# Pair 0's mixing weights and the application's first four steps in the last slots of the stage of K and Q

### What is the reference?

```python
def _L1_conv_ref(x, Wk, bk, Wq, bq, Wv, bv, Wr, br, head_count):
    k = jax.nn.relu(_conv1x1(x, Wk, bk).reshape(B, head_count, hk, N))
    q = jax.nn.relu(_conv1x1(x, Wq, bq).reshape(B, head_count, hk, N))
    v = _conv1x1(x, Wv, bv).reshape(B, head_count, hv, N)
    context = jnp.einsum('bhkn,bhvn->bhkv', k, v)
    attended = jnp.einsum('bhkv,bhkn->bhvn', context, q)
    return _conv1x1(attended.reshape(B, Cv, H, W), Wr, br)
...
x = x + _L0_conv_ref(_ln_c(x), ...)          # first block
t = t + _L0_ffn_ref(_ln_t(t), ...)
x = x + _L1_conv_ref(_ln_c(x), ...)          # second block: the change is here
t = t + _L1_ffn_ref(_ln_t(t), ...)           # batch norm of t W^T, then a recurrence over tokens
```

### What was edited?

The two blocks `linear_context` and `linear_apply` become two classes whose parts are called from within the block of `experts`, after the stage of K and Q on each engine. `LinearContext` does its work once for pair 0 and once for pairs 1 to 3. Pair 0's stands in the slots 8 to 5 from the end of the stage of K and Q. `LinearApply` runs its slots -7 to -4, four of them, in the last four slots of that stage, and the others after it. The sums of pairs 1 and 2, and of pair 3, stand in the slots 3 and 1 from the end, and the rest of these pairs' chain beside the application's slots -2 to 0. The application takes its buffers over from the stage of K and Q, other PSUM banks, and one bank for the chain.

```diff
@@ steps
     for s in range(SIDES * last, NCH):
+        if between:
+            between(s)
         step(*divmod(s, SIDES))
@@ class LinearAttention
+    def run_tensor(self, pe):
+        ctx, app = self.context, self.apply
+
+        def ahead(s):
+            if s == NCH - 7:
+                ctx.turn(pe, FIRST_PAIR)
+            elif s == NCH - 6:
+                ctx.product(pe, FIRST_PAIR)
+            elif s == NCH - 5:
+                ctx.mixed(pe, FIRST_PAIR)
+
+        def behind(s):
+            app.begin(app.tensor, pe, s)
+
+        def ahead_of_apply(s):
+            if s == -2:
+                ctx.turn(pe, OTHER_PAIRS)
+            elif s == -1:
+                ctx.product(pe, OTHER_PAIRS)
+            elif s == 0:
+                ctx.mixed(pe, OTHER_PAIRS)
+        steps(pe, 6, lambda k, u: self.tensor(pe, k, u), ahead, behind, start=0)
+        steps(pe, 8, lambda k, u: app.tensor(pe, k, u), ahead_of_apply, start=-3)
...
+    def run_vector(self, dve):
+        ctx, app = self.context, self.apply
+
+        def behind(s):
+            if s == NCH - 8:
+                ctx.sums(dve, FIRST_PAIR, 1)
+                ctx.parts(dve, FIRST_PAIR)
+            elif s == NCH - 7:
+                ctx.turned_back(dve, FIRST_PAIR)
+            elif s == NCH - 6:
+                ctx.heads(dve, FIRST_PAIR)
+            elif s == NCH - 5:
+                ctx.mix_out(dve, FIRST_PAIR)
+            elif s == NCH - 3:
+                ctx.sums(dve, (1, 3), 3)
+            elif s == NCH - 1:
+                ctx.sums(dve, (3, 4), 4)
+                ctx.parts(dve, OTHER_PAIRS)
+            app.begin(app.vector, dve, s)
+
+        def behind_apply(s):
+            if s == -2:
+                ctx.turned_back(dve, OTHER_PAIRS)
+            elif s == -1:
+                ctx.heads(dve, OTHER_PAIRS)
+            elif s == 0:
+                ctx.mix_out(dve, OTHER_PAIRS)
+        steps(dve, 6, lambda k, u: self.vector(dve, k, u), behind=behind, start=0)
+        steps(dve, 8, lambda k, u: app.vector(dve, k, u), behind=behind_apply, start=-3)
...
+class LinearContext:
...
+    def sums(self, dve, pairs, chunks):
+        dve.wait_ge(self.a1.kxs, PER * chunks)
+        v = self.r.kx.rearrange("p (a j c) -> p a c j", j=PER, c=self.D)[:, pairs[0]:pairs[1], :, :]
+        self.link(dve, self.nc.vector.tensor_reduce(self.by_pair(self.sum, pairs, self.D), v, AX.X, ALU.add))
...
+    def turn(self, pe, pairs):
+        pe.wait_ge(self.s.d, self.done(pairs, 3))
+        for a in range(*pairs):
+            at = (a - pairs[0]) * P
+            mm = self.nc.tensor.transpose(self.bank[0:C, at:at + P], self.kx[:, a * C:(a + 1) * C], self.m.w("I"))
+        mm.then_inc(self.s.tp, 1)
...
+class LinearApply:
...
+        self.zP, self.xsP, self.wxP = [m.PS[5], m.PS[3]], m.PS[6], [m.PS[2], m.PS[4]]
...
+    def begin(self, part, eng, s):
+
+        if s >= NCH - 4:
+            part(eng, *divmod(s - NCH - 3, SIDES))
...
+        i, two, _, _ = chunk(k, u, 7)
+        if live(i):
+            if isinstance(i, int) and i in (0, PER):
+                self.a1.context.wait_mix(act, OTHER_PAIRS if i else FIRST_PAIR)
+            nc.scalar.activation(self.mixw[two], m.work[:, cols(pair_of(k, u, 7)[0], P)], ACT.Copy,
+                                 scale=m.w("one")).then_inc(s.mw, 1)
@@ experts, TensorE (the other engines likewise)
-            steps(pe, 6, lambda k, u: second.tensor(pe, k, u), start=0)
+            second.run_tensor(pe)
@@ build
         experts(nc, m, r, x)
-        linear_context(nc, m, r)
-        linear_apply(nc, m, r)
         batch_norm_factors(nc, m, r)
```

More of the change, by code:

```diff
@@ L485, in __init__ @@
         self.norm = turn_norm(nc, m, self.s, self.side, m.w("eps6"))
+        self.context = LinearContext(nc, m, out, self.s)
+        self.apply = LinearApply(nc, m, out, self)
     def begin(self, part, eng, s):
@@ new lines, in run_scalar, with run_gpsimd @@
+    def run_scalar(self, act):
+        app = self.apply
+        steps(act, 6, lambda k, u: self.scalar(act, k, u), behind=lambda s: app.begin(app.scalar, act, s), start=0)
+        steps(act, 8, lambda k, u: app.scalar(act, k, u), start=-3)
+    def run_gpsimd(self, pool):
+        app = self.apply
+        def behind(s):
+            if s == NCH - 8:
+                self.context.zeros(pool)
+            app.begin(app.gpsimd, pool, s)
+        steps(pool, 6, lambda k, u: self.gpsimd(pool, k, u), behind=behind, start=0)
+        steps(pool, 8, lambda k, u: app.gpsimd(pool, k, u), start=-3)
@@ L492, in load, with run_sync @@
+    def run_sync(self, sp):
+        for i in range(2, NCH):
+            self.load(sp, *divmod(i, SIDES))
+        self.apply.sync(sp)
     def load(self, sp, k, u):
@@ L603, in vector, with __init__, done, by_pair @@
                                     m.w("BK1").unsqueeze(1).to_broadcast([P, T, P]), ALU.add).then_inc(s.kb, 1)
+FIRST_PAIR, OTHER_PAIRS = (0, 1), (1, PAIRS)
+class LinearContext:
+    def __init__(self, nc, m, r, a1):
+        self.nc, self.m, self.r, self.a1 = nc, m, r, a1
+        self.s = m.sems("c1", "zero", "d", "tp", "ctx", "mix")
+        self.D = C + 1
+        self.sum, self.kx = r.cut(PAIRS * self.D), r.cut(PAIRS * C)
+        self.back, self.head, self.diag = [r.cut(PAIRS * n) for n in (P, P, C)]
+        self.mix = m.work[:, 0:PAIRS * P]
+        self.bank = m.PS[7]
+        self.link = chain(self.s.d)
+    def done(self, pairs, n):
+        return n if pairs == FIRST_PAIR else 9 + 1 + n
+    def by_pair(self, ap, pairs, width, q=slice(0, P)):
+        return ap[q, pairs[0] * width:pairs[1] * width].rearrange("p (a c) -> p a c", c=width)
+    def in_bank(self, pairs, width, q=slice(0, P)):
+        return self.bank[q, 0:(pairs[1] - pairs[0]) * width]
+    def zeros(self, pool):
+        self.nc.gpsimd.memset(self.head, 0.0).then_inc(self.s.zero, 1)
+    def sums(self, dve, pairs, chunks):
+        dve.wait_ge(self.a1.kxs, PER * chunks)
+        v = self.r.kx.rearrange("p (a j c) -> p a c j", j=PER, c=self.D)[:, pairs[0]:pairs[1], :, :]
+        self.link(dve, self.nc.vector.tensor_reduce(self.by_pair(self.sum, pairs, self.D), v, AX.X, ALU.add))
+    def parts(self, dve, pairs):
+        n = pairs[1] - pairs[0]
+        for h in range(2):
+            q = slice(h * C, (h + 1) * C)
+            self.link(dve, self.nc.vector.tensor_copy(self.by_pair(self.kx, pairs, C, q),
+                                                      self.by_pair(self.sum, pairs, self.D, q)[:, :, 1 - h:1 - h + C]))
+        for h in range(2):
+            q = slice(h * C, (h + 1) * C)
+            self.link(dve, self.nc.vector.tensor_tensor(
+                self.by_pair(self.diag, pairs, C, q), self.m.w("I2")[q, :].unsqueeze(1).to_broadcast([C, n, C]),
+                self.by_pair(self.sum, pairs, self.D, q)[:, :, h * C:h * C + 1].to_broadcast([C, n, C]), ALU.mult))
+    def turn(self, pe, pairs):
[4 more added lines that the diff above has]
+        mm.then_inc(self.s.tp, 1)
+    def turned_back(self, dve, pairs):
+        dve.wait_ge(self.s.tp, 1 + pairs[0])
+        up = slice(0, C)
+        self.link(dve, self.nc.vector.tensor_copy(self.back[up, pairs[0] * P:pairs[1] * P], self.in_bank(pairs, P, up)))
+    def product(self, pe, pairs):
+        pe.wait_ge(self.s.d, self.done(pairs, 6))
+        for h in range(2):
+            q = slice(h * C, (h + 1) * C)
+            self.nc.tensor.matmul(self.in_bank(pairs, C, q), self.m.w("WV1")[0:C, 0:C],
+                                  self.by_pair(self.back, pairs, P, slice(0, C))[:, :, h * C:(h + 1) * C], start=True,
+                                  stop=False, skip_group_check=True)
+        self.nc.tensor.matmul(self.in_bank(pairs, C), self.m.w("BV1"), self.diag[:, pairs[0] * C:pairs[1] * C],
+                              start=False, stop=True, skip_group_check=True).then_inc(self.s.ctx, 1)
+    def heads(self, dve, pairs):
+        n = pairs[1] - pairs[0]
+        dve.wait_ge(self.s.zero, 1)
+        dve.wait_ge(self.s.ctx, 1 + pairs[0])
+        for h in range(2):
+            q = slice(h * C, (h + 1) * C)
+            self.link(dve, self.nc.vector.tensor_tensor(
+                self.by_pair(self.head, pairs, P, q)[:, :, h * C:(h + 1) * C],
+                self.in_bank(pairs, C, q).rearrange("p (a c) -> p a c", c=C),
+                self.m.w("HEAD")[q, :].unsqueeze(1).to_broadcast([C, n, C]), ALU.mult))
+    def mixed(self, pe, pairs):
+        pe.wait_ge(self.s.d, self.done(pairs, 8))
+        for a in range(*pairs):
+            at = (a - pairs[0]) * P
+            mm = self.nc.tensor.matmul(self.bank[:, at:at + P], self.head[:, a * P:(a + 1) * P], self.m.w("WR1"),
+                                       start=True, stop=True)
+        mm.then_inc(self.s.mix, 1)
+    def mix_out(self, dve, pairs):
+        dve.wait_ge(self.s.mix, 1 + pairs[0])
+        self.link(dve, self.nc.vector.tensor_copy(self.mix[:, pairs[0] * P:pairs[1] * P], self.in_bank(pairs, P)))
+    def wait_mix(self, eng, pairs):
```

(171 more changed lines are left out.)

### What does the profiler show before the change?

The page is one execution under the profiler, slowest core; times in us unless marked ns, Lnnn a source line. Parts: engine busy times, 40 slices in busy tenths (PEclk is TensorE's granted clock), DMA queues, the critical chain, the costliest instruction groups (busy, mean ns, idle before and its releaser), DMA issues. The chain is left out here.

```text
span 791.6 us, 17233 instructions
## 1 busy us (share of the span) xinstructions
PE 686.8 (87%) x4148; PEld 397.8 (50%) x4176; DVE 646.4 (82%) x1898; ACT 472.5 (60%) x1040; POOL 449.4 (57%) x903
## 2 busy tenths in 40 slices
PE   5999999488599989999999889999986999968970
PEld 3666665224443443444433335777753455536860
DVE  4999997599778788788788777777755999978997
ACT  2666665027778778778776224666651565647980
POOL 3555553525477777677777575665530666650570
PEclk9999999599699999999999999999996999998995
DMA  5222220003444453454343321212201444420019
GB/s 178 81 67 66 69 65 1 28 1 106 133 126 137 112 134 106 133 132 131 110 130 95 97 62 53 75 73 80 80 2 63 178 185 166 179 80 1 1 55 371
DMA packets 40672, 78.00 MB, mean 99 GB/s; under 512 B 5424, under 2 KB 5552, under 8 KB 40496
## 3 DMA queue, kind: packets, MB, share of 16 engines
q1 hardware_dynamic: 40624, 77.46, 30.5%
HBM read 18.71 MB, written 16.78 MB: 45 GB/s over the span
## 5 line engine op out<-in xcount | busy, mean ns | idle before, releaser
L316 POOL TENSOR_TENSOR YA<-YA 128x512 f32<-128x512 f32 x96 | 100.1, 1042 | 110.3 <-DVE YA L303 82.9
L1168 DVE TENSOR_TENSOR YA<-PS,YA 128x512 f32<-128x512 f32 x192 | 125.3, 683 | 22.3 <-PE PS L1068 17.7
L270 DVE BATCH_NORM_STATS2 YA<-PS 128x6 f32<-128x64 f32 x768 | 109.7, 217 | 27.5 <-PE PS L262 27.5
L1088 PE MATMUL PS<-YA 128*64 128x512 f32 x512 | 123.8, 605 | 0.0
L1006 ACT ACTIVATE YA<-YA,small 64x256 f32 (+1 forms) x128 | 107.4, 839 | 4.7 <-DVE small L810 1.4
L943 POOL TENSOR_TENSOR YA<-YA 128x512 f32<-128x512 f32 x64 | 81.4, 1275 | 33.2 <-ACT YA L996 33.2
L262 PEld LDWEIGHTS PS<-W,YA 128*128 128x128 f32 x384 | 46.9, 144 | 49.6 <-issue 40.4
L262 PE MATMUL PS<-W,YA 128*128 128x128 f32 x384 | 60.0, 281 | 12.3 <-DMA YA<-x_dram 9.0
L1068 PE MATMUL PS<-YA 128*128 128x512 bf16 x171 | 62.6, 388 | 8.8 <-DVE YA L1168 3.3
L307 ACT ACTIVATE YA<-YA,W 128x8 f32<-128x8 f32 x96 | 28.5, 297 | 67.4 <-POOL YA L290 67.4
L303 DVE TENSOR_TENSOR YA<-PS,YA 128x512 f32<-128x512 f32 x96 | 65.3, 680 | 3.9 <-POOL YA L284 2.1
(11 more groups left out here) (199 smaller groups left out, 1607.9 us busy)
## 6 DMA issues: line engine op xcount, KB each, us to landing
YA<-x_dram SPq DMA_DIRECT2D x64, 256.0 KB, 2.8
X<-YA SPq DMA_DIRECT2D x64, 256.0 KB, 2.3
YA<-YA SPq DMA_DIRECT2D x128, 128.0 KB, 2.3
YA<-X SPq DMA_DIRECT2D x32, 256.0 KB, 2.3
x_scratch<-YA SPq DMA_DIRECT2D x32, 256.0 KB, 2.3
out_dram<-X SPq DMA_DIRECT2D x16, 512.0 KB, 5.0
W<-wpk_dram SPq DMA_DIRECT2D x1, 1032.0 KB, 6.2
YA<-mpk_dram SPq DMA_DIRECT2D x1, 778.0 KB, 6.0
```

The source lines that it names most:

```text
L270: ins = nc.vector.bn_stats(side.st[par][:, 6 * g:6 * (g + 1)], side.tok[par][:, g * C:(g + 1) * C])
L316: nc.gpsimd.tensor_tensor(views(side.xT[four]), views(side.xT[four]), groups(side.rstd[par]), ALU.mult).then_inc(s.norm, 1)
L1088: mm = nc.tensor.matmul(moP[h * C:(h + 1) * C, :], mw("WE")[:, e * C:(e + 1) * C], xg[2 * e + h], start=False, stop=(e == E // 2 - 1), ski ...
L1168: nc.vector.tensor_tensor(xg[q], gbD[q % 2][:, :], dup[four][q % 2], ALU.mult).then_inc(s.xgd, 1)
```

### What were the times without the change?

| | before |
|---|---|
| median of three runs | 793.92 us (793.22 to 794.72) |
| the profiled execution: its own time | 793.35 us |
| its span in the profile | 791.6 us |
| mean granted clock of TensorE | 0.951 |
| busy share: TensorE, VectorE, ScalarE, GpSimd | 87%, 82%, 60%, 57% |

### What did the forecast say?

The prediction took TensorE to bound the K and Q stage and VectorE the application, with a block of about 13 us between them. 11 us gained less about 1, put at about 10.4, off 793.9 gave 783.5 us, range 780.3 to 787.8.

### Faster or slower?

Run time went down by 1.0%.

The changed kernel takes 785.53 us (median of four runs, 784.98 to 786.21) against 793.57 us (792.78 to 794.72) of the kernel before, run beside it: 8.0 us less, a ratio of 0.9896 with a 95% interval of 0.9883 to 0.9908. The profiled execution took 786.21 us, its span is 784.1 us, and the mean granted clock is 0.959, before 0.951. The two profiled executions, on which all that is read from traces rests, differ by 7.1 us (793.35 and 786.21).

The account below looks back on a forecast made before the run.

Parts of the forecast that it names:

- TensorE loses about 2 us before the drain: End of the K and Q stage: TensorE waits about 1 us for pair 0's sum; small matmuls and copies take another.
- TensorE's last slots end at about 595, and chunk 3's addition near 602.8: Drain of K and Q: products (1.02 us a chunk) and transposes lengthen the slots; VectorE has 2.8 us of sum left.
- Chunk 5's addition starts near 608, 11 us ahead: Application's sixth addition on VectorE: forecast near 608, 11 us before the old 619.00.
- The copies and products for pairs 1 to 3 take about 1 us of that back: Application's first steps: these operations among VectorE's steps cost about 1 us of the lead once VectorE is the limit.
- The way to the other side, in-order waits between the two engines: Rival: TensorE-VectorE waits over 1.5 us in each of eight mixed slots, ending near 796 us; slower by over 0.2%: 0.04.
- The rest of the kernel shifts as a whole: After chunk 5's addition: the rate is the same, so everything later shifts, by about 10.4 us.

### Why was the prediction right, and which term was too small?

The prediction was 783.5 us with a range of 780.3 to 787.8; measured were 785.53 us. The direction and the mechanism were right, and the gain was forecast at 10.4 us where it is 8.0 us. (The forecast's own terms, 11 us at chunk 5 less 1, give 10.0.) Times below that are called the trace's come from one profiled execution of each kernel, which show a gain of 7.2 us up to the batch norm's aggregation.

The main cause of the gain is that the chain which makes the mixing weights no longer stands alone between the stage of K and Q and the application. In the kernel before it ran from 591.43 to 603.95 us, with TensorE and VectorE waiting for each other in turn. With the joined block, banks and buffers kept but the chain made for all pairs at once between the stages, the kernel took 793.17 us, as before. With the chain spread as in the change, but the application begun only after the stage of K and Q, it took 787.66 us. So spreading the chain brings most of the gain, 5.5 us; the application's four early steps bring the rest, 2.1 us by the medians and 1.1 us by the trace. In the trace that rest is not the filled pipeline, as the early steps are only 0.1 us ahead at chunk 4's addition, counted from the same place in the stage of K and Q. It arises behind it, where TensorE ran at its lower clock in the execution without them: two of its products took 1.81 and 1.92 us instead of 1.02. Why the clock fell there, and whether it does in every execution, stays open.

Point by point:

- **TensorE loses about 2 us before the drain.** It lost 3.0 us: the slot that is fourth from the end started at 586.20 us instead of 583.27, though slot 8 from the end had started 0.1 us earlier. The wait for pair 0's sum and copies was 1.29 us, forecast as 1, and the small matmuls and copies took the rest. Giving TensorE's part one slot of slack did not help (786.39 us, and 0.3 us less to the first addition in the trace): TensorE then waited 0.85 us for a chunk's centring instead. So the cost goes with VectorE's 2.3 us of sum, copies and products in one slot rather than with the place of the transposes; no run spread those 2.3 us.
- **TensorE's last slots end at about 595, and chunk 3's addition near 602.8.** The slots ended at 598.1 and the addition at 603.10. That the second time was met is luck: the forecast does not say how it comes from 595 to 602.8, and its time for the slots was 3 us short. What sets the addition is VectorE and not TensorE's slots: ahead of chunk 2's addition it has 2.55 us of sum, copies and products for pairs 1 to 3, of which the forecast had only the sum there. Leaving out the whole of these pairs' chain, and not only its part beside the application's steps, gained a further 2.4 us by the medians and 3.2 us in the trace.
- **Chunk 5's addition starts near 608, 11 us ahead.** It started at 609.02, 9.98 us ahead.
- **The copies and products for pairs 1 to 3 take about 1 us of that back.** This is the step that failed: the term was mis-sized. From chunk 5's addition to chunk 8's the lead over the kernel before fell by 2.8 us, to 7.1. The part of the chain that stands beside the application's first steps costs 2.9 us by the medians and 3.4 us by the trace: without it the kernel took 782.60 us. With VectorE's operations of it kept and TensorE's left out, the kernel took 784.15 us. So VectorE's operations are 1.0 us of the cost by the trace (1.6 by the medians), near the forecast's size, and TensorE's part, which the forecast did not price, is 2.4 us (1.4 by the medians). TensorE's chain matmuls wait for the last work of VectorE's slot before, and the application's products and their followers, standing behind them, reach VectorE late (waits of 0.40, 0.74 and 0.74 us, which were gone without those matmuls). The 0.40 us are the lower clock's on these matmuls: in another execution with the same work at the same place, but TensorE back at the full clock almost 3 us sooner, that wait was not there. That VectorE's share came near 1 us is partly luck, as its three operations are busy for 1.81 us and the forecast does not say that some of it would be hidden.
- **The way to the other side, in-order waits between the two engines.** The forecast's rival named the mechanism that gave gain back, at a size that did not come: it needed 13 us, and the whole chain of pairs 1 to 3, its own operations included, costs 6.6 us by the trace (5.4 by the medians), 3.2 in the drain and 3.4 beside the application's first steps.
- **The rest of the kernel shifts as a whole.** It did: from chunk 8's addition to the batch norm's aggregation both kernels take 84 us (83.99 before, 83.88 after).

Left open: whether the gain's missing part can be had by putting the chain's product and mixing matmuls behind the application's products within a slot, or their turn a step earlier. Neither was tried. How much of a median the low clock accounts for is open too, as each kernel has one profiled execution.

### What carries over to other kernels?

A serial chain that is spread among the slots of a pipeline costs more than its own operations: count, for each link, which later instruction of the same engine must wait behind it, and until when the other engine lets it start. Here the waits that came with the other engine's part cost as much again as the operations by the medians (1.4 and 1.6 us), and twice as much by the traces (2.4 and 1.0 us). Work that is put into a drain should be weighed against the engine that is busy there afterwards, which need not be the one that bound the stage: here it was VectorE and not TensorE.

### What did the runs show of the hardware?

TensorE's lower clock did not go with the gap between the stages; a shorter gap brought it back. Behind 3.41 us of idle time in the changed kernel, four transposes took 1.08 us where they take 0.60 us at the full clock, and the application's next product 1.92 us instead of 1.02. The granted clock reads 0.58 between 600 and 605 us, a mean of stretches at 1.2 and 2.4 GHz: it is 1.00 until 600.5 us and 0.50 from 601. With no chain of pairs 1 to 3 the same stretch read 1.00. With the application begun only after the stage of K and Q, the clock fell too, to 0.51 in 608 to 610 us, though no single idle time of TensorE in the 15 us before was longer than 1.93 us.

What the low clock costs depends on what stands there. Without the late part of the chain it cost nothing: from chunk 2's addition to chunk 8's the kernel took 17.64 us with the clock down to 0.50 for part of the way, and 17.75 us at the full clock when the whole chain was left out. In the changed kernel it cost 0.4 us: it lasted until 607.5 us and slowed the chain's matmuls, while in the execution with one slot of slack, with the clock back at 1.00 from 605 us, chunk 5's addition came at 608.62 instead of 609.02. In the execution with the application begun only after the stage, the low clock met two of the application's products, which took 1.81 and 1.92 us, and VectorE waited 0.81 and 1.58 us behind them, against 0.40 and 0.74 in the changed kernel.

The Trainium skill, "TensorE: Matmul & The Clock Gate", "Part 1: The HAM clock gate", says that the throttled state is the default and that activity releases it, with half and full rate as the two states. The trace of the changed kernel agrees: the nearly doubled durations stand behind the idle time, and from 608 us, with TensorE at work since 601.54, the clock was 1.00 again.
